# Layernorm statistics of a token tile: kept in HBM and read back in place of a second computation

### What is the reference?

```python
xn = _layernorm(x)                       # x: (4, 4096, 1024), mean and var over the last axis
# attention part
qkv = xn @ Wqkv + bqkv;  q, k, v = split(qkv, 3)
q = q / norm(q);  k = k / norm(k)
kv = sum(k * v, over tokens)             # needs all 4096 tokens of the batch
att = (q * kv) @ Wout + bout
# feed-forward part, D 1024, H 4096
h = silu(xn @ w1.T * w1_s) * (xn @ w2.T * w2_s)
h = gelu(h @ h1.T * h1_s);  h = gelu(h @ h2.T * h2_s)
return x + att + h @ w3.T * w3_s
```

### What was edited?

The statistics of group 1 are stored to a scratch tensor in HBM after they are computed, in the first phase. Before the output products of tile 0 they are loaded back into `u_b` and `rstd_b`, and `plan_stats` is no longer called for group 5. The normalized chunks of group 5 are computed from them, as before two at a time among the output products.

```diff
             st["act_tmp_u"] = t2
+            st["stats_t5t6"] = (t5, t6)
...
+        ustats = nc.dram_tensor("ustats_scratch", [128, 2 * TT], F32)
...
             for t in range(NT1):
...
+                if t == 1:
+                    t5_, t6_ = st["stats_t5t6"]
+                    tsv1 = S.op("sync", lambda e: e.dma_start(
+                        out=ustats.ap()[:, :TT], in_=u_b[:, :]),
+                        waits=[t6_], inc="s_ba")
+                    tsv2 = S.op("sync", lambda e: e.dma_start(
+                        out=ustats.ap()[:, TT:], in_=rstd_b[:, :]),
+                        waits=[t5_, tsv1], inc="s_ba")
+                    st["act_tmp_u"] = [st["act_tmp_u"], tsv2]
...
                 if t + 1 < NT2:
-                    emit_xn = plan_stats(g + 1, "PA", "PB", defer_xn=True,
-                                         via_region=False)
+                    t_lu = S.op("sync", lambda e: e.dma_start(
+                        out=u_b[:, :], in_=ustats.ap()[:, :TT]),
+                        waits=list(xn_toks_g[3]), inc="s_bb")
+                    t_lr = S.op("sync", lambda e: e.dma_start(
+                        out=rstd_b[:, :], in_=ustats.ap()[:, TT:]),
+                        waits=list(xn_toks_g[3]) + [t_lu], inc="s_bb")
+                    xn_toks5 = []
+                    xn_toks_g[5] = xn_toks5
+
+                    def emit_xn(c, g_=g):
+                        jx, xslot, tx = dma_x(c, T0MAP[5])
+                        ta = S.op("vector", lambda e, i=xslot: e.tensor_mul(
+                            tmp_f[:, :], i[:, :], rstd_b[:, :]),
+                            waits=[tx, t_lr], inc="s_dv")
+                        tb2 = S.op("vector", lambda e, c_=c: e.tensor_tensor(
+                            xn_sl(5, c_), tmp_f[:, :], u_b[:, :], ALU.subtract),
+                            waits=[ta, t_lr, war[REGION[5]]], inc="s_dv")
+                        xs_ring.set_free(jx, ta)
+                        xn_toks5.append(tb2)
```

### What does the profiler show before the change?

One profiled execution on the slowest core, in us unless ns is written; L12 is line 12 of the kernel. 1 busy time (PEld: TensorE's weight loads), 2 busy tenths in 40 slices (PEclk: granted clock), 3 DMA queues, 4 the chain that ended last, 5 costly groups with the idle time before them and its releaser, 6 DMA issues.

```text
span 3023.3 us, 30319 instructions; the slowest of 8 cores (2986.7 to 3023.3 us)
## 1 busy us (share of the span) xinstructions
PE 2848.8 (94%) x12795; PEld 1278.5 (42%) x13056; DVE 378.7 (13%) x440; ACT 464.6 (15%) x463; POOL 219.9 (7%) x420
## 2 busy tenths in 40 slices
PE   3985999999999999999987899999999999999988
PEld 0332444444444444444433344444444444444433
DVE  3463112540000000000022121100000000000011
ACT  1553111630000000000020121110000000000100
POOL 0000000110000000000000000000000000000000
PEclk9997999999999999999998999999999999999999
DMA  4544444874444444444446644444444444444454
GB/s 106 112 91 105 70 73 81 142 127 76 76 76 77 76 77 77 77 77 77 77 105 132 132 73 74 78 76 77 77 77 77 77 77 77 75 76 76 74 104 105
DMA packets 71989, 262.15 MB, mean 87 GB/s; under 512 B 8240, under 2 KB 8368, under 8 KB 71856
## 3 DMA queue, kind: packets, MB, share of 16 engines
q0 software_dynamic: 59904, 218.13, 44.1%
q1 hardware_dynamic: 11952, 42.07, 4.7%
HBM read 469.88 MB, written 8.39 MB: 158 GB/s over the span
## 4 chain that ended last, share of the span: by engine, by line
PE 84%; DMA 4%; DVE 1%; ACT 1%; issue 1%; SPq 0%; DVEq 0%; ACTq 0%
PE PD L198 24%; PE PC L198 23%; PE PB L198 19%; PE PA L198 19%; DMA xs<-x_fm 3%; DMA out_fm<-os 1%; DVE os L724 1%; DVE os L718 0%; ACT os L690 0%; ACT Ab L648 0%; ACT sq L222 0%; DVE Gb L211 0%; DVE tmp_f L249 0%; DVE rstd_b L254 0%; SPq L728 0%
## 5 line engine op out<-in xcount | busy, mean ns | idle before, releaser
L198 PE MATMUL PC<-Gb,wr 128*128 128x512 bf16 x2039 | 473.0, 382 | 24.5 <-DVE Gb L274 22.5
L198 PE MATMUL PD<-Gb,wr 128*128 128x512 bf16 x2044 | 469.9, 380 | 2.1 <-issue 0.2
L198 PE MATMUL PB<-Gb,wr 128*128 128x512 bf16 x1687 | 389.2, 381 | 6.1 <-DVE rstd_b L254 4.1
L198 PE MATMUL PD<-Ab,wr 128*128 128x512 bf16 x1503 | 352.6, 386 | 38.7 <-ACT os L690 37.3
L198 PE MATMUL PC<-Ab,wr 128*128 128x512 bf16 x1507 | 347.1, 381 | 4.0 <-ACT os L690 2.1
L198 PE MATMUL PA<-Gb,wr 128*128 128x512 bf16 x1507 | 345.2, 380 | 1.7
L198 PEld LDWEIGHTS PC<-Gb,wr 128*128 128x128 bf16 x2080 | 203.1, 98 | 273.7 <-issue 30.9
L198 PEld LDWEIGHTS PD<-Gb,wr 128*128 128x128 bf16 x2080 | 203.8, 98 | 246.8 <-issue 2.5
L198 PEld LDWEIGHTS PB<-Gb,wr 128*128 128x128 bf16 x1728 | 169.2, 98 | 209.8 <-issue 6.9
L191 POOL DMA_DIRECT2D wr<-h_t x256 | 135.1, 528 | 1616.6 <-PE PB L198 772.8
L198 PEld LDWEIGHTS PD<-Ab,wr 128*128 128x128 bf16 x1536 | 151.8, 99 | 226.3 <-issue 51.3
(11 more groups left out here) (93 smaller groups left out, 1023.3 us busy)
## 6 DMA issues: line engine op xcount, KB each, us to landing
wr<-h_t POOLq DMA_DIRECT2D x256, 512.0 KB, 5.1
wr<-w_t POOLq DMA_DIRECT2D x96, 512.0 KB, 5.5
xs<-x_fm SPq DMA_DIRECT2D x64, 512.0 KB, 5.3
wr<-wqkv_t POOLq DMA_DIRECT2D x56, 512.0 KB, 6.4
out_fm<-os SPq DMA_DIRECT2D x16, 512.0 KB, 3.6
wr<-wout_t POOLq DMA_DIRECT2D x8, 512.0 KB, 6.1
cst<-consts SPq DMA_DIRECT2D x1, 64.0 KB, 1.8
ones_sb<-ones_bf SPq DMA_DIRECT2D x1, 32.0 KB, 3.0
```

The costliest lines, as they stand in the source:

```text
L198: e.matmul(p[:, h * 512:(h + 1) * 512], l, r, start=a, stop=b),
```

### How fast was the old version?

| what | value |
|---|---|
| runs | 3010.9, 3199.89, 3243.08 us |
| profiled execution: time / span | 3024.86 us / 3023.3 us |
| spans of the 8 cores | 2986.7 to 3023.3 us |
| PE busy | 2848.8 us (94%) |
| DVE, ACT busy | 378.7 us (13%), 464.6 us (15%) |
| mean granted TensorE clock, by core | 0.979 to 0.983 |
| DMA of that core | 262.15 MB, 87 GB/s |

### What was expected?

Where the change acts, TensorE was taken to set the pace, waiting for the fifth statistics. Gains of 21.1 and 1.5 us less one microsecond, about 22 us, off 3010.9 to 3024.9 us gave 2993 us, range 2975 to 3012.

### Did it help?

The kernel now needs 0.84% less time.

The changed kernel takes 0.9916 of the time of the kernel before (95% interval 0.9893 to 0.994). Of the profiled 3024.86 us that is 25 us less, 18 to 32 us by the interval. The profiled execution took 2995.47 us; its slowest core, core 4 again, spans 2993.9 us.

The account below looks back on a forecast made before the run.

Parts of the forecast that it names:

- The main term: Between the last h2 product and the first w3 product: without the statistics, w3 comes 21.1 us earlier.
- The clock term: First w3 group: its 16 products regain full pace, 3.62 us instead of 5.14, giving another 1.5 us.
- The microsecond for the activation table: Near the q norm: a table that the statistics loaded is loaded later, so one microsecond is taken off the gain.
- The added transfers: Two stores after u_b at 126.4 us and two loads landing during the hidden layers were claimed to lie off the path.
- The rival: Output projection: its three waits for the second output buffer, 26.7 us, double, giving about 3016 us; no separate chance given.
- The sum: Whole kernel: the terms together save about 22 us, under 1%.

### Why was the prediction right, and where its terms were off?

**The cause.** The kernel is faster because the second computation of one tile's layernorm statistics stood alone between the last product of the second hidden layer and the output projection, where the program gave TensorE nothing else to do. From the start of the Gelu that empties the PSUM tile PC at the end of h2 to the first w3 product it took 28.95 us, mean of 8 cores, and takes 8.27 us without it. With the new stores and loads added but the computation kept, that stretch was 29.25 us and the time 1.0011 of the old one (0.9988 to 1.0033): within some 7 us, the removal is the whole effect.

**What the stretch was made of.** Little of it was TensorE's own work. With its 32 products alone put back, unfed and unread, the stretch was 13.50 us, 5.2 more than without them. With six of the eight x loads left out of the old computation it was 21.49 us, 7.5 less than 28.95: the waits for x chunks, and the lower clock that came with them. Between these two runs lie 21.49 - 13.50 = 8.0 us, for the casts, the squares and the chain of Ln and Exp, behind which ScalarE copies the projection out of PC (its eviction). Of these, 2.2 us stand behind the start of the projection, whose first product is 9.15 us ahead of that of w3 with the Ln and Exp in ScalarE's order and 6.91 us without. The others stand before it, where the trace of the run without the loads has ScalarE's squares start 2.4 us after the Gelu and run 9.09 us for eight, while TensorE waits 3.3 us for squares and 0.3 us for casts on core 2. No run took the squares out alone, so that they set this part is read from the trace, and not shown by an experiment. The parts overlap one another in the old kernel: the prices hold in this order of removal. The kernel before shows these waits by name, in TensorE's waits of core 4, 1500 to 1745 us (us in total, times, longest):

```profile
PE PA L198 <- DVE xb L217: 6.7, 4, 4.7
PE PB L198 <- ACT sq L222: 2.9, 1, 2.9
PE PC L198 <- ACT os L690: 2.1, 1, 2.1
```

They sum to 11.7 us of the 21.2 us that this core gained in the stretch. With 6.9 us for the 32 products at full pace, as the run with the bare products has them, and less the wait of 1.5 us for the Gelu that they covered, 17.1 us are told. The other 4.1 us are products at the lower clock (granted 0.53 from 1537 to 1546.5 us) and gaps too short for the table. The distance between two fixed points of the timeline has all of it.

**The main term** was forecast as 21.1 us on the profiled core, from the Gelu's end and two groups of 3.62 us. It measured 29.51 - 8.27 = 21.2 us. Adding durations along the path that remains gave a good number because that path has one wait in it, and its row was in the old trace. That it agrees to 0.1 us is luck: the groups start 3.45 us apart and not 3.62, which made the path 0.34 us too long, and the projection started 0.25 us after the Gelu's end (1532.65 - 1532.40), which the sum left out.

**The clock term** was forecast as 1.5 us, from 5.14 us between the starts of two groups less the duration 3.62 us of one. Start against start it is 5.14 - 3.45 = 1.7 us on the profiled core; over the 8 cores it is 1.05 us, because three of them ran the first w3 group at the full rate before as well. On these three the lower clock fell on another group. Core 0 before the change, the two first groups of the projection and the first of w3:

```profile
1549.43 4.17 PE L198 MATMUL PC<-qkvt,wr 128*128 128x512 bf16 x16
1553.43 3.62 PE L198 MATMUL PD<-qkvt,wr 128*128 128x512 bf16 x16
1558.63 3.61 PE L198 MATMUL PC<-Ab,wr 128*128 128x512 bf16 x16 [1.57 <-ACT os L690]
```

The first group of the projection took 4.00, 4.78 and 5.12 us on cores 0, 2 and 5, and 3.45 or 3.46 us on the five others. It cost little there, because w3 had to wait for ScalarE's eviction of PC anyway: that wait was 1.57, 0.80 and 0.47 us instead of 2.09. So a slow group shows in the time only where nothing else holds the next one. In the old trace of core 4 the products between 1537 and 1545 us start 0.43 us apart, after a wait of 4.69 us for an x chunk:

```profile
1537.53 1.01 PE L198 MATMUL PA<-xb,ones_sb 128*128 128x512 bf16 x2 [4.69 <-DVE xb L217]
1538.34 1.06 PE L198 MATMUL PB<-sq,ones_sb 128*128 128x512 bf16 x2
1539.19 0.63 PE L198 MATMUL PA<-xb,ones_sb 128*128 128x512 bf16 x1
```

The granted clock of core 4 before, in three stretches (its ends, its length, busy time of PE, PEld, which is TensorE's weight loads, DVE, ACT and POOL, then the granted clock, and DMA's share and GB/s):

```profile
1537.00:1546.50 9.50, 7.05 (x17) 2.18 (x19) 2.47 (x4) 4.22 (x4) 0.00 (x0) 0.53 0.63 179
1546.50:1555.70 9.20, 7.11 (x33) 3.06 (x32) 3.63 (x3) 5.62 (x6) 0.53 (x1) 1.00 0.20 49
1555.70:1560.84 5.14, 4.92 (x16) 1.99 (x18) 4.37 (x5) 1.06 (x1) 0.00 (x0) 0.67 0.77 195
```

It was 0.53 in the statistics, 1.00 in the projection and 0.67 in the first w3 group, which follows the wait of 2.09 us; from 1531 to 1540 us after the change it is 1.00. The two levels are 1.2 and 2.4 GHz. The Trainium skill, page "TensorE: Matmul & The Clock Gate", section "Wait — 56ns, not 53.3ns?", gives 426.7 and 215.7 ns from start to start for 512 columns at the two levels; the trace agrees, with 0.43 us here and 3.45 / 16 = 0.216 us in the groups of 16.

**The microsecond for the activation table** was too much. The load of the Ln table did move to the q norm of tile 1, as these lines of ScalarE on core 4 after the change show (before, that Ln had no load ahead of it, and the load stood in the statistics, 1.28 us at 1550.85):

```profile
1735.61 1.28 ACT L318 ACT_TABLE_LOAD   x1 [0.93 <-PE PA L198]
1736.90 1.02 ACT L318 ACTIVATE os<-PA 128x1024 f32<-128x1024 f32 x1
1738.02 1.06 ACT L322 ACTIVATE os<-os 128x1024 f32<-128x1024 f32 x1
1739.15 1.28 ACT L528 ACT_TABLE_LOAD   x1
1740.44 1.11 ACT L528 ACTIVATE sil<-PB,cst 128x1024 bf16<-128x1024 f32 x1
```

ScalarE does this while TensorE goes on without a wait: its groups for PB, PC and PD start at 1735.25, 1738.71 and 1742.16 us. The first Silu came 34.41 - 34.27 = 0.14 us later behind the first q chunk, and the stage after it was 0.14 us shorter on every core (1102.17 to 1102.03 us), so from the first q chunk to the end of h2 of tile 1 the load cost nothing. The Trainium skill, page "ScalarE: Activation LUTs", section "What ACT_TABLE_LOAD costs", has about 1283 ns for a load; the trace agrees with 1.28 us. The drain of about 1380 ns that the section adds to it for a switch does not show here: the load starts 0.07 us after the activation before it ends (1739.08), and the next activation 0.01 us after the load. The price for the kernel is another matter, since ScalarE had slack there.

**The added transfers** were forecast as free. They nearly are. The step that missed something is that the loads "land during the hidden layers": they start at 550 us, while keys and values of the other half are computed from fresh weights, and on four of the 8 cores a weight then came late. TensorE's waits on core 0, 535 to 700 us, after:

```profile
PE PC L198 <- DMA wr<-wqkv_t: 1.2, 1, 1.2
```

On cores 2, 4 and 7 it is 0.3 to 0.6 us. The kernel before has no such wait on any core, and with the stores and loads added to the old computation three cores had one (0.3 to 1.4 us). The stage is 0.4 us longer in the mean (1220.13 against 1219.74 us).

**The rival**, that the projection's three waits for its second output buffer would double, did not come true, and could not have been told from one core. (Its price, about 3016 us, was counted from the fastest run; from the forecast of 2993 us it would be 3020.) On core 4 the waits were 26.7 us before and are this after, in TensorE's waits from 1527 to 1725 us (total, times, longest):

```profile
PE PD L198 <- ACT os L719: 24.1, 3, 8.3
```

Over the cores they lay between 5.1 and 26.7 us before and between 6.6 and 25.4 us after, and the sum of the 8 cores is 119.9 us before and 120.2 us after. That the two sums agree so well is chance. In the profiled execution with the transfers added and the old computation kept the sum was 66.3 us, without six of the x loads 105.7 us, and with the bare products 124.4 us. One execution differs from another by up to 7 us a core in the mean, so the runs rule out a doubling on all cores, and not a small change. Where the waits come from is read from the trace. On core 4 before, 1500 to 1745 us, five idle times of ScalarE ahead of an eviction into the buffer ended with a store out of it, and four of VectorE ahead of the addition that a store follows ended with an x chunk:

```profile
ACT os L690 <- DMA out_fm<-os: 102.8, 5, 32.3
DVE os L724 <- DMA xs<-x_fm: 22.7, 4, 7.3
```

That the order of stores and x loads in one queue is the cause, as the prediction had it, was not tried.

**The sum** was 22 us; the stages that the change touches give 21.7 - 0.4 = 21.3 us in the mean of the cores. The rest of the difference in the profiled spans of core 4 (29.4 us) is scatter of single executions: its last output stage was 10 us shorter and its way to the first Silu 5 us longer, where the mean of the cores is 308.2 us before and after. That the measured ratio means 25 us rather than 21 is inside its interval of 18 to 32 us. That the profiled 2995.47 us lie within 3 us of the forecast 2993 us is luck in part: single executions of the changed kernel took 2987 to 3010 us. What the runs confirm is the stretch and its terms.

### What carries over to other kernels?

A small statistic that is computed twice is worth keeping even at the price of a round trip through HBM, if the second computation stands where TensorE has no other work: here 1 MB out and 1 MB back replaced a chain of loads (4 MB of x), casts, squares and products that held TensorE for 21 us, though its products alone were worth 5 us. Price such a piece by the distance between the last product before it and the first product behind it, and subtract the path that stays; neither the busy time nor the listed waits give that number alone. And look at all cores before a difference of 10 us is read into one of them.

### What did the runs show that was not expected?

- On core 4 the 512 KB transfers of the statistics took longer than the weights' 5.1 to 7.2 us (medians): 7.4 and 9.7 us to land for the stores, 10.3 and 11.4 us for the loads. Over the 8 cores the loads took 8.6 to 11.4 us and the stores 4.1 to 9.7 us, so only the loads were longer everywhere. From the profile after, DMA issues of core 4 (size and median us to landing):

```profile
ustats_scratch<-u_b SPq DMA_DIRECT2D x1, 512.0 KB, 7.4
ustats_scratch<-rstd_b SPq DMA_DIRECT2D x1, 512.0 KB, 9.7
u_b<-ustats_scratch SPq DMA_DIRECT2D x1, 512.0 KB, 10.3
rstd_b<-ustats_scratch SPq DMA_DIRECT2D x1, 512.0 KB, 11.4
```

- The projection's waits for its second output buffer differ between cores of one execution by a factor of five (5.1 to 26.7 us), with the same program and the same sizes. What decides a core's share was not tried.
- Taking six of the x loads out also left the clock higher in the profiled execution: the first w3 group took 3.45 us on all 8 cores, against 5.1 us on five of the 8 before and on three of the 8 with the stores and loads added to the old computation. A wait of 2.90 us and one of 2.09 us stayed in that run on core 2, and the granted clock from 1528 to 1553 us was 1.00 there; over 25 to 29 us around this place it was 1.00 on five cores and 0.94 on three. So the wait of 2.09 us ahead of w3 does not lower the clock by itself. What does was not tried.
